# Routed experts in half chunks of 64 rows, turned so that the rows are stationary

## The edit

A chunk now has 64 rows (`R`), and there are 256 of them, still in 16 streams, now of 16 chunks each. A step takes eight chunks, so there are 32 steps; two half chunks share the 128 partitions of one row tile, one SBUF tile for the rows and one PSUM tile for their results. TensorE holds the turned rows stationary, 64 columns of the array for each half chunk, and streams the 176 columns of the first weights. The hidden units come out by row and so are turned again (`turn_hidden`, with a new VectorE copy `hidden`), and the second product also has 64 stationary columns per half chunk. The two halves `j` of a step are chained: `turn_rows` of the following step stands between them. The weight ring still has 16 buffers and therefore holds two steps instead of four quads. Row loads move from SyncE's queue to ScalarE's. The tensors in device memory shrink with the padding. Scatters stay at four for each step. The two runs of idle matmuls, before and after the experts' loop on TensorE, are gone. The written orders of the turns are also changed in places.

```diff
-CHUNKS = E_N + (PAIRS - E_N) // P + 1
+R = P // 2
+CHUNKS = E_N + (PAIRS - E_N) // R + 1
 STREAMS = 16
 STREAM = CHUNKS // STREAMS
-QUADS = CHUNKS // 4
+STEPS = CHUNKS // 8
 IA, IB = 128, I_N - 128
-WW = KT * (IA + 64) + 2 * D
-CAP = P + NB * L
-SPARE = CHUNKS - PAIRS // P
-X_ROWS = E_N * CAP + (SPARE + 1) * P
+WW = KT * I_N + 2 * D
+CAP = R + NB * L
+SPARE = CHUNKS - PAIRS // R
+X_ROWS = E_N * CAP + (SPARE + 1) * R
 XW = D + 8
-Y_ROWS = PAIRS + (E_N + SPARE + 1) * P
+Y_ROWS = PAIRS + (E_N + SPARE + 1) * R
...
-RING = STREAMS // 4
+RING = 4
+SLOTS = STREAMS // 8
...
-        w1 = [t[:, 0:KT * (IA + 64)].rearrange("p (k i) -> p k i", k=KT) for t in w_all]
+        w1 = [t[:, 0:KT * I_N].rearrange("p (k i) -> p k i", k=KT) for t in w_all]
         w2a, w2b = [t[:, WW - 2 * D:WW - D] for t in w_all], [t[:, WW - D:WW] for t in w_all]
-        xc_row = [t[:, 0, :] for t in ring(STREAMS, P, 1, XW)]
-        xcT, hs, yc = ring(4, P, 2 * KT, P), ring(4, P, 3, P), ring(4, P, 2, D)
+        xc_row = [t[:, 0, :] for t in ring(4 * RING, P, 1, XW)]
+        xcT, hs, hT, yc = ring(4, P, 2 * KT, P), ring(4, P, 3, P), ring(4, P, 3, P), ring(4, P, 2, D)
...
             "turn": {
-                "act": """D1 u0 u1 u2 D2k u3 u4 u5 u6 u7 u8 u9 D4 u10 S0 u11 S1 u12 D4m S2 u13 u14 B6a B6b C1 f0 f1 C2 f2 C2v f3 f4 f5 Z1k f6 f7 Z1v Z1q Z2""",
+                "act": """u0 D1 u1 u2 D2k u3 u4 u5 u6 u7 u8 u9 D4 u10 S0 u11 S1 D4m u12 S2 u13 u14 B6a B6b C1 f0 f1 f2 C2 C2v f3 f4 f5 f6 Z1k f7 Z1v Z1q Z2""",
-                "pool": """u1 u2 G0 G1 A3p u3 u4 G2 G3 G4 u5 u6 G5 D3n u7 G6 G7 u8 u9 G8 A5n u10 G9 u11 G10 A6n u12 C2v G11 C2h B8 D6""",
+                "pool": """G0 u1 u2 G1 A3p u3 u4 G2 G3 G4 u5 u6 G5 D3n u7 G6 u8 G7 G8 A5n u9 u10 G9 G10 u11 A6n u12 C2v G11 D6 C2h B8""",
...
-            def load_rows(c):
-                s = c.slot(RING)
-                rows = quad_values(sp, c, 1, X_ROWS - P)
-                need(sp, "m_xT", 2 * (c.no - (RING - 1)))
-                need(sp, "m_ids", c.no - (RING - 1))
-                for n, row in enumerate(rows):
-                    sp.dma_start(xc_row[4 * s + n], x_rows[bass.ds(row, P), :]).then_inc(S[f"m_x{s}"], 16)
-
             def load_weights(c):
-                s = c.slot(RING)
-                experts = quad_values(sp, c, 0, E_N)
-                need(sp, "m_y", 2 * (c.no - (RING - 1)))
-                for n, e in enumerate(experts):
-                    sp.dma_start(w_all[4 * s + n], d["e_w"][bass.ds(e, 1)].rearrange("o p c -> p (o c)"), cond=e < E_N
-                                 ).then_inc(S[f"m_w{s}"], 16)
-
-            def load(c):
-                load_rows(c)
-                load_weights(c)
-
-            for n in range(2):
-                load_weights(Quad(0, n))
-            sp.wait_ge(S["d_scat"], 16 * TT * TOPK * NB)
-            for n in range(2):
-                load_rows(Quad(0, n))
-            quad_loop(sp, [load], begin=2)
+                s = c.slot(SLOTS)
+                need(sp, "m_y", c.no - (SLOTS - 1))
+                for half, name in enumerate("ab"):
+                    for n, e in enumerate(half_values(sp, c, 0, half, E_N)):
+                        sp.dma_start(w_all[8 * s + 4 * half + n], d["e_w"][bass.ds(e, 1)].rearrange("o p c -> p (o c)"), cond=e < E_N
+                                     ).then_inc(S[f"m_w{s}{name}"], 16)
+
+            step_loop(sp, [load_weights])
...
-                for k in range(4):
-                    s, n = 2 * c.slot(2) + k // 2, 4 * c.slot(RING) + k
-                    pool.indirect_dma_start(y_rows, bass.IndirectOffsetOnAxis(ap=ids[:, n:n + 1].bitcast(U32), axis=0), yc[s][:, k % 2, :], None
-                                            ).then_inc(S[f"m_st{s}"], 16)
-
-            quad_loop(pool, [None, None, spread])
+                for n in range(4):
+                    s, at = c.slot(2), 4 * c.slot(RING) + n
+                    pool.indirect_dma_start(y_rows, bass.IndirectOffsetOnAxis(ap=ids[:, at:at + 1].bitcast(U32), axis=0),
+                                            yc[2 * s + n % 2][:, n // 2, :], None).then_inc(S[f"m_st{s}"], 16)
+
+            step_loop(pool, [None, spread])
...
 
-            def turn_rows(c):
-                pe.wait_ge(S[f"m_x{c.slot(RING)}"], c.before(RING) * 64 + 64)
+            def turn_rows(c, j):
+                if j == 0:
+                    pe.wait_ge(S[f"m_x{c.slot(RING)}"], c.before(RING) * 128 + 128)
+                need(pe, "m_xT_out", 2 * c.no + j - 1)
+                for a in range(2):
+                    row = xc_row[4 * c.slot(RING) + 2 * j + a]
+                    for kt in range(KT):
+                        at = (a * KT + kt) * P
+                        t = turn(psum(j, at, at + P), row[:, kt * P:(kt + 1) * P])
+                t.then_inc(S["m_xT"], 1)
+
+            def inner(c, j):
+                s, n = c.slot(SLOTS), 2 * c.slot(2) + j
+                pe.wait_ge(S[f"m_w{s}{'ab'[j]}"], c.before(SLOTS) * 64 + 64)
+                pe.wait_ge(S["m_xT_out"], 2 * c.no + j + 1)
+                need(pe, "m_hs", 2 * c.no + j - 1)
+                for a in range(2):
+                    for kt in range(KT):
+                        for half in range(2):
+                            h = half * R
+                            mm = pe.matmul(bank[h:h + R, 2 + j, a * I_N:(a + 1) * I_N], xcT[n][:, a * KT + kt, h:h + R],
+                                           w1[8 * s + 4 * j + 2 * a + half][:, kt, :], start=(kt == 0), stop=(kt == KT - 1))
+                mm.then_inc(S["m_h"], 1)
+
+            def turn_hidden(c, j):
+                n = 2 * c.slot(2) + j
+                pe.wait_ge(S["m_hs"], 2 * c.no + j + 1)
+                need(pe, "m_hT_out", 2 * c.no + j - 1)
+                for a in range(2):
+                    turn(psum(4 + j, a * P, (a + 1) * P), hs[n][:, a, :])
+                turn(psum(4 + j, 2 * P, 3 * P), hs[n][:, 2, :]).then_inc(S["m_hT"], 1)
+
+            def outer(c):
+                s = c.slot(SLOTS)
                 for j in range(2):
-                    s = 2 * c.slot(RING) + j
-                    need(pe, "m_xT_out", 2 * c.no + j - 1)
-                    for h in range(2):
-                        for kt in range(KT):
-                            at = (h * KT + kt) * P
-                            t = turn(psum(j, at, at + P), xc_row[2 * s + h][:, kt * P:(kt + 1) * P])
-                    t.then_inc(S["m_xT"], 1)
-
-            def inner(c):
-                pe.wait_ge(S[f"m_w{c.slot(RING)}"], c.before(RING) * 64 + 64)
+                    pe.wait_ge(S["m_xT_out"], 1)
+                    pe.wait_ge(S["m_hT_out"], 2 * c.no + j + 1)
+                    if j == 0:
+                        need(pe, "m_y_out", 2 * c.no)
+                    for a in range(2):
+                        for half in range(2):
+                            h, rows = half * R, slice(a * R, a * R + IB)
+                            pe.matmul(bank[h:h + R, 6 + a, j * D:(j + 1) * D], hT[2 * c.slot(2) + j][rows, 2, h:h + R],
+                                      w2b[8 * s + 4 * j + 2 * a + half][rows, :], start=True, stop=False, skip_group_check=True)
+                    for a in range(2):
+                        for half in range(2):
+                            h = half * R
+                            mm = pe.matmul(bank[h:h + R, 6 + a, j * D:(j + 1) * D], hT[2 * c.slot(2) + j][:, a, h:h + R],
+                                           w2a[8 * s + 4 * j + 2 * a + half], start=False, stop=True, skip_group_check=True)
+                mm.then_inc(S["m_y"], 1)
+
+            def begin(c):
+                if first(c.no):
+                    for j in range(2):
+                        turn_rows(c, j)
+
+            def whole(c):
+                following = None if isinstance(c.no, int) and c.no == STEPS - 1 else Step(c.i, c.off + 1)
                 for j in range(2):
-                    s, n = 2 * c.slot(RING) + j, 2 * c.slot(2) + j
-                    pe.wait_ge(S["m_xT_out"], 2 * c.no + j + 1)
-                    need(pe, "m_hs", 2 * c.no + j - 1)
-                    for h in range(2):
-                        for kt in range(KT):
-                            pe.matmul(psum(2 + j, h * P, (h + 1) * P), w1[2 * s + h][:, kt, 0:IA], xcT[n][:, h * KT + kt, :],
-                                      start=(kt == 0), stop=(kt == KT - 1))
+                    inner(c, j)
                 for j in range(2):
-                    s, n = 2 * c.slot(RING) + j, 2 * c.slot(2) + j
-                    for kt in range(KT):
-                        for h in range(2):
-                            mm = pe.matmul(bank[h * 64:(h + 1) * 64, 2 + j, 2 * P:3 * P], w1[2 * s + h][:, kt, IA:IA + 64],
-                                           xcT[n][:, h * KT + kt, :], start=(kt == 0), stop=(kt == KT - 1))
-                    mm.then_inc(S["m_h"], 1)
-
-            def outer(c):
-                for j in range(2):
-                    s, n = 2 * c.slot(RING) + j, 2 * c.slot(2) + j
```

(154 more changed lines are left out.)

5 lines of the change are left out of this document (2 added, 3 removed), and 8 rows, old and new, of the table ORDER.

## What the kernel has to compute

```python
x = hidden_states.reshape(-1, orig_shape[-1])          # 2048 tokens
router_logits = x @ gate_w.T                           # 64 experts
probs = jax.nn.softmax(router_logits, axis=-1)
topk_w, topk_idx = jax.lax.top_k(probs, K)             # K = 6
topk_w = topk_w / jnp.sum(topk_w, axis=-1, keepdims=True)
combine = jnp.sum(jax.nn.one_hot(topk_idx, E, dtype=x.dtype) * topk_w[..., None], axis=1)
h = jax.nn.silu(jnp.einsum('th,eih->tei', x, experts_w1))   # 256 -> 176
y = jnp.einsum('tei,ehi->teh', h, experts_w2)               # 176 -> 256
routed_out = jnp.einsum('teh,te->th', y, combine)
g, u = jnp.split(x @ shared_gate_up.T, 2, axis=-1)
shared_out = jax.nn.silu(g) * u @ shared_down.T
return (routed_out + shared_out).reshape(orig_shape)
```

## Where the time went without the edit

| what | value |
|---|---|
| profiled execution's own time | 1115.78 us |
| its span | 1113.2 us |
| TensorE busy, whole span | 1013.6 us (91%) |
| loop over the sequences with the last scatters, up to the first row load of the experts | 0 to 732 us |
| first row loads to the experts' first matmul | 732.5 to 750.6 us |
| experts on TensorE | 750.6 to 1050.8 us |
| weights of one expert, one load | 448 KB |
| rows of one chunk of 128, one load | 132 KB |
| VectorE copy of turned rows or results, 128x512 | 0.69 us |
| ScalarE silu of a pair of chunks, 128x384 | 0.49 us |
| GpSimd scatter of 128 result rows, one instruction | 0.96 us, and 0.30 us to the next |
| granted TensorE clock, mean | 0.97 |

### Its profile

The page is one execution under the profiler, slowest core; times in us unless marked ns, Lnnn a source line. Parts: engine busy times, 40 slices in busy tenths (PEclk is TensorE's granted clock), DMA queues, the critical chain, the costliest instruction groups (busy, mean ns, idle before and its releaser), DMA issues. The chain is left out here.

```text
span 1113.2 us, 20980 instructions
## 1 busy us (share of the span) xinstructions
PE 1013.6 (91%) x6531; PEld 824.9 (74%) x6531; DVE 631.3 (57%) x2071; ACT 338.2 (30%) x1035; POOL 457.8 (41%) x516
## 2 busy tenths in 40 slices
PE   8888999999999999999999798779989989899996
PEld 6765878778778778778777577568778878777774
DVE  4535476776776776767666545634444545344356
ACT  1235264263353452453442531011111111011233
POOL 2123152192191381371461632515454645454612
PEclk9899999999999999999999899899899989898999
DMA  9497690511312313114014100299485776767285
GB/s 364 136 255 143 163 268 11 123 45 53 85 49 74 68 44 93 44 44 116 17 40 119 36 25 30 78 329 381 147 304 179 237 245 205 243 204 256 81 319 214
DMA packets 102919, 163.28 MB, mean 147 GB/s; under 512 B 26865, under 2 KB 77010, under 8 KB 100434
## 3 DMA queue, kind: packets, MB, share of 16 engines
q1 hardware_dynamic: 85394, 113.31, 35.2%
q0 software_dynamic: 12288, 33.96, 8.2%
q10 hardware_dynamic: 5184, 15.36, 3.8%
HBM read 139.32 MB, written 61.87 MB: 181 GB/s over the span
## 5 line engine op out<-in xcount | busy, mean ns | idle before, releaser
L612 POOL TENSOR_TENSOR prob<-prob,rec 128x512 f32<-128x512 f32 x96 | 99.6, 1046 | 64.7 <-DVE rec L1429 64.1
L1154 ACT ACTIVATE prob<-bank,nmx 128x128 f32<-128x128 f32 (+1 forms) x256 | 104.7, 426 | 43.9 <-DVE nmx L1423 43.0
L1423 DVE TENSOR_REDUCE nmx<-bank 128x2 f32<-128x512 f32 (+1 forms) x96 | 65.9, 687 | 53.8 <-PE bank L843 52.9
L637 POOL DMA_INDIRECT x_rows<-x_copy,desti x84 | 84.6, 1007 | 18.2 <-issue 18.2
L1147 ACT ACTIVATE probT<-bank 128x512 f32<-128x512 f32 x96 | 57.5, 599 | 74.3 <-PE bank L707 71.9
L707 PE MATMUL bank<-cst,prob 128*128 128x128 f32 x384 | 60.5, 281 | 10.5 <-ACT probT L1147 5.0
L903 PE MATMUL bank<-h2T,w_up 128*128 128x256 f32 x256 | 65.9, 380 | 0.0
L905 PE MATMUL bank<-h2T,w_in 128*128 128x256 f32 x256 | 65.7, 379 | 0.0
L627 POOL TENSOR_TENSOR products<-z,products 128x512 bf16<-128x512 f32 x8 | 9.3, 1158 | 132.3 <-ACT products L1135 132.3
L304 POOL TENSOR_TENSOR spare<-ones_row 128x1 f32<-128x1 f32 x49 | 9.4, 191 | 128.2 <-DVE d_wk L1654 64.5
L707 PEld LDWEIGHTS bank<-cst,prob 128*128 128x128 f32 x384 | 43.8, 144 | 22.1 <-POOL prob L612 10.4
(11 more groups left out here) (387 smaller groups left out, 2497.5 us busy)
## 6 DMA issues: line engine op xcount, KB each, us to landing
w_in<-in_e_w SPq DMA_DIRECT2D x20, 448.0 KB
w_up<-in_e_w SPq DMA_DIRECT2D x20, 448.0 KB
w_down<-in_e_w SPq DMA_DIRECT2D x20, 448.0 KB
products<-in_e_w SPq DMA_DIRECT2D x20, 448.0 KB
prob<-in_e_w SPq DMA_DIRECT2D x20, 448.0 KB
probT<-in_e_w SPq DMA_DIRECT2D x20, 448.0 KB
actT<-in_e_w SPq DMA_DIRECT2D x20, 448.0 KB
x_rows<-sgt SPq DMA_DIRECT2D x1, 8320.0 KB, 29.0
```

Source lines behind the costliest of these rows:

```text
L612: pool.tensor_tensor(p, p, r, ALU.mult).then_inc(S["b_scaled"], 1)
L637: pool.indirect_dma_start(x_rows, bass.IndirectOffsetOnAxis(ap=desti[:, n:n + 1].bitcast(U32), axis=0), rows[:, n // TOPK, :], None).then_ ...
L1154: i = act.activation(prob[:, u % PROBS, h * w:(h + 1) * w], psum(u % 2, h * w, (h + 1) * w), ACT.Exp, bias=nmx[:, u, h:h + 1], accum_out=s ...
L1423: dve.tensor_reduce(nmx[:, u, 0:512 // w], bank[:, u % 2, :].rearrange("p (h k) -> p h k", k=w), AX, ALU.max, negate=True).then_inc(S["b_m ...
```

## On the chip

The edit cost 2.8% of the run time.

The changed kernel takes 1149.16 us (ten executions, 1142.16 to 1153.11), against 1115.47 us for the kernel before in the same comparison. The ratio is 1.028, with a 95% interval of 1.024 to 1.032: slower, where 1034 us had been forecast. The profiled execution has a span of 1152.1 us, against 1113.2 us.

What follows compares the result with a forecast made beforehand. The prediction took TensorE to set the experts' pace, with other engines close after the change: 4.9 us a step for TensorE, floor 5.8, 6.8 taken. 32 steps make 218 us instead of 300, 82 saved: 1034 us, range 1000 to 1070.

Steps and rivals of the forecast that it cites:

- 6.8 us a step: Experts' stage: the time taken for each of 32 steps, above a floor of 5.8 us; 218 us in all, 82 us saved.
- TensorE's step: Experts' stage: TensorE's work falls to 4.9 us a step, 158 us over 32 steps, from 6.66 us a quad, 266 us.
- The new first product: Experts on TensorE: 16 matmuls on half the columns, run in pairs, take 1.40 us instead of 2.81.
- The large part of the second product: Experts on TensorE: it halves from 1.92 to 0.96 us a step.
- The small part: Experts on TensorE, second product: it stays near 1.06 us a step.
- the turns: Experts on TensorE: eight turns of rows stay at 0.87 us; turning the hidden units adds 0.65 us a step.
- the other engines: Experts, per step: ScalarE 5.6 us with row loads and silu, GpSimd's scatters 5.2, VectorE about 5; floor 5.8 us.
- the 205 us that the bytes were put at: Experts' DMA: rows, results and weights need about 205 us at about 334 GB/s, some 20 of them before the first matmul.
- The short notice for weights, one step ahead: Experts' weight ring: it looks one step ahead instead of three quads, so steps with many new experts will wait.
- The way to a slower kernel that the prediction named: Experts: late weights and ScalarE held up at issues make 10.5 us a step, 336 us, kernel 1152 us; slower given 0.03.
- The new orders of the turns: Written orders of the turns: put at nothing, together with the idle matmuls left out.
- The stage was taken as 300 us: Experts' stage before the change: said to take 300 us of the span, with TensorE setting the pace.

## Afterwards

### Why the prediction was wrong

**Main cause of the outcome.** While GpSimd's indirect scatters of results are under way, the signals with which TensorE releases the other engines come up to 4 us late, and the change puts two such signals into every step where the next work must wait for them. The prediction had no term for a wait from signal to signal, and this is the step that turned the sign: it took 6.8 us a step, and 11.1 were measured. With the four scatters of a step replaced by plain stores of as many bytes, the changed kernel fell from 1149.16 to 1068.47 us, and no signal of TensorE was more than 0.03 us late. Chaining the two products in the old tiling, with the scatters left in, made the kernel before 172 us slower; in the three of its 40 quads whose signals came in time TensorE waited 0.15 us between the products, against 2.6 us on average over all 40. In the 2 x 2 of tiling and stores, the experts take 310.7 us (old, scatters), 355.0 (new, scatters), 267.7 (old, plain), 264.3 (new, plain). The scatters thus cost the old form 43 us and the new one 91 us; the difference of 48 us more than makes up the 44 us by which the stage grew.

Of the 91 us, some 55 are time in which TensorE stands still (77 against 22 us). The other 35 are the same matmuls taking 278 us instead of 243, at a granted clock of 0.89 instead of 0.98. No run sets the clock apart from the waits; that it is low because TensorE waits is argued, not shown. The kernel gained 81 us rather than 91, as the profiled execution of the changed kernel was 5 us above its median and the other stages were some 5 us longer with plain stores.

**TensorE's step was put at 4.9 us: mis-sized.** Added up from the parts of a quad, TensorE's work for a step (512 rows, as in a quad) was put at 4.9 us, 158 us in all. Measured without late signals it is 7.6 us, as the chain of waits of the changed kernel with plain stores shows for one step:

```profile
903.64 2.39 PE bank L1037 x32
906.02 1.68 PE bank L698 x14
907.70 0.29 issue
907.99 0.66 PE bank L1059 x8
908.66 1.01 PE bank L1064 x8
909.67 0.59 PE bank L1059 x8
910.26 1.01 PE bank L1064 x7
```

In the chain of waits of the kernel before, the small part of the first product stands as "x16" with 1.02 us, and I read that as 16 matmuls. They were 8, each with two records for f32 operands; a turn has one. The new first product has 16 matmuls and hence 32 records: 2.39 us, not 1.40 (scaled from the row as it should have been, 2.81). The large part of the second product takes 2.02 us, not 0.96: it has twice as many matmuls, two at a time, and so takes as long as before. Sharing the array between two halves of 64 columns only makes up for each using half of it. The small part takes 1.25 us (1.06 forecast), the turns 1.68 (1.52 forecast). With the gap of 0.29 us the step costs 7.6 us where a quad cost 6.7, and what remains of the gain is 32 steps against 40: 244 us against 266, so 22 us saved, not the 108 that these terms gave for TensorE (82 after the allowance for the other engines). Of the 22 us most went again: the stage took 264.3 us, as 13 us of waits for late weights and some 8 us at a clock of 0.98 come on top of the 244.

The Trainium skill, "TensorEngine Tiling (Array Packing)", section "Theoretical Speedup", gives up to a factor of two where a dimension is 64 or less. The trace agrees for pairs on 64 columns: in the kernel before, 8 matmuls on 64 columns took 1.02 us in pairs, and 8 on 128 columns took 1.79. But the factor is against one matmul on 64 columns alone, and the kernel before filled all 128 columns in its large matmuls.

**The other engines were put just under the pace: nearly right, but they were not the limit.** They were put at up to 5.8 us a step, and 6.8 taken. In the changed kernel with plain stores they all kept up with a step of 8.3 us on average. ScalarE's eight row loads went out every 0.65 us, not every 0.52, so with silu it needed some 6.5 us a step, not 5.6; the DMA engines had a share of 0.73 at 223 GB/s. No run came near the 205 us that the bytes were put at.

**The short notice for weights, one step ahead, was taken as the risk: wrong as the main cause.** TensorE waited 2.8 us for weights in the changed kernel (13 us once the scatters were gone and the steps short), and leaving all reloads out moved it from 1149.16 to 1143.43 us, within its spread.

**The way to a slower kernel that the prediction named had the right size for the wrong reason, by luck.** It was put at 10.5 us a step and 1152 us, from late weights and ScalarE held up at its issues; measured were 11.1 us and 1149 us, from signals late among the scatters. It got a chance of 0.03, since I added up busy times and never asked what a step costs from signal to signal. The rows had a hint: in the trace of the kernel before, more than half of TensorE's signals in the experts' stage (128 of 221) already came over 0.3 us late, but little waited for them at once.

**The new orders of the turns were put at nothing: wrong.** Alone in the kernel before they took it from 1120.93 to 1106.52 us, a ratio of 0.9875 (0.9803 to 0.9947), with the first row load 10 us sooner. The idle matmuls that the change leaves out were not run by themselves; the stretch behind the experts, where 58 of them stood, changed by 1.8 us.

**The stage was taken as 300 us**, from where the chain of waits enters it at 750.6 us. The first turns of rows start at 737.0 us and the first product at 740.0 in the trace, so the stage is 310.7 us.

### What to carry to other kernels

Before a software pipeline is shortened, take from the trace not only how busy each engine is, but how long after its producer's end each consumer starts; a lag that one stage of slack hides becomes part of every step once the slack is gone. Where indirect scatters run beside a chained stage, keep their bursts short or put them beside work on whose signals nobody waits, and issue stores that need no indirect addresses from SyncE or ScalarE. And count matmuls in the source, not in the profile's "x16", before scaling a row to a new shape.

### What the runs showed of the hardware

- While GpSimd issues indirect DMAs back to back, TensorE's semaphore increments arrive late, by up to 4 us. In the experts' stage 128 of 221 were over 0.3 us late in the kernel before and 105 of 209 in the changed one (104 of these among 152 that fell into a burst of scatters, 1 among the other 57). With plain stores of as many rows by SyncE or ScalarE none of 222 and none of 236 was.
- VectorE and ScalarE were not held up in this way. Of the changed kernel's VectorE increments in the bursts 40 are on record, all within 0.03 us, and 28 have no record; behind VectorE's copies whose increment has no record TensorE still began 0.10 to 0.15 us after the copy's end, in all 15 cases where it stood waiting.
- The length of a burst counts. In the loop over the sequences of the kernel before, whose scatters write token rows, none of 71 increments of TensorE near a single scatter was late, and 20 of 75 near two or three in a row were, with 1.4 us at most; in the experts, with bursts of mostly four, the latest came 4.1 us late. The late ones often come through about 1 us behind the end of a scatter, and more often than not of the last of the burst.
- What holds the signals back no run here shows. The profile estimates the ends of matmuls, so it is also open whether the increment alone is late or the end of the work behind it. No run spaced the scatters of the experts out, or had plain stores issued by GpSimd.
- The granted clock was lowest where TensorE waited most; which of the two caused the other no run sets apart. In the experts' stage it was 1.00 with TensorE busy for 99.5% of the time (old tiling, plain stores), 0.98 and 0.94 at 92% and 94% (new tiling with plain stores; kernel before), and 0.89 and 0.78 at 78% and 75% (changed kernel; chained quads).
